# Linear stage of a cross-attention layer: magnitudes for the rounding in PSUM, two VectorE operations per tile, turned rows copied by VectorE, product over three PSUM banks, 16 row buffers

### Which function is being tuned?

```python
def _quant_e4m3(t):
    amax = jnp.max(jnp.abs(t)).astype(jnp.float32)
    scale = jnp.maximum(amax / 448.0, 1e-12)
    return (t.astype(jnp.float32) / scale).astype(jnp.float8_e4m3fn), scale

def _L0_ffn_ref(x, weight):
    w_fp8, w_scale = _quant_e4m3(weight)
    x2d = x.reshape(-1, x.shape[-1])                  # 8192 x 1024
    x_fp8, x_scale = _quant_e4m3(x2d)
    acc = jnp.matmul(x_fp8.astype(f32), w_fp8.T.astype(f32))
    return (acc * (x_scale * w_scale)).astype(jnp.bfloat16).reshape(x.shape)

x = x + _L0_xattn_ref(_layernorm(x), ctx_512, Wq, Wkv_expand, Wout)
x = x + _L0_ffn_ref(_layernorm(x), weight)
```

### What was edited?

VectorE had four operations per tile in half of the tiles (`value_v`, `constant_g`, sum, `rounded`) and three in the others. Now it has three in every tile: the sum (`shifted`), the difference (`rounded`) and the copy of the turned rows (`copy_rt`). ScalarE makes the magnitudes as `Abs(x * a + b)`, times 2^20 - 4, straight into PSUM, and `v` for every tile; no bits are cut from them any more. The four PSUM tensors become one of eight banks: the two products overlap in their middle bank (banks 0 and 1, banks 1 and 2), the turned rows have bank 3 alone, and the two magnitudes have banks 4 to 7. A product runs its unshared half first, then the transposes of the next tile, then the half in the shared bank. The row tiles have 16 buffers, of which 8 are in the space of a matrix of the attention stage, and the first 4 loads start earlier.

```diff
-        ps_s = scope.enter_context(nc.psum_tensor("ps_s", [P, H], F32))
...
+        ps_all = scope.enter_context(nc.psum_tensor("ps_all", [P, 4 * H], F32))
+        ps_s, ps_o, ps_x, ps_p = (ps_all[:, i * H:(i + 1) * H] for i in range(4))
...
-        X2 = 8
-        x2 = [tile_space[:, i, :] for i in range(X2)]
+        X2 = 16
+        x2_m = flat(m_buf).bitcast(F32).rearrange("p (i h) -> p i h", h=H)
+        x2 = [x2_m[:, i, :] for i in range(8)] + [tile_space[:, i, :] for i in range(8)]
...
-        r_ps = [ps_x[:, 0:HALF].bitcast(BF16), ps_p[:, 0:HALF].bitcast(BF16)]
-        y_ps = [ps_s, ps_o]
+        y_ps = [ps_all[:, 0:H], ps_all[:, HALF:HALF + H]]
+        r_ps = ps_all[:, 3 * HALF:4 * HALF].bitcast(BF16)
+        u_ps = [ps_x, ps_p]
...
-            def turn_r(t, e, first):
+            def turn_r(t, e, first=False):
                 pe.wait_ge(r_ready, t + 1)
                 if not first:
-                    pe.wait_ge(rt_ready, t - 1)
-                turn(r_ps[e], r_t[e], r_full, ident_bf)
-
-            def linear(t, e, first, between=lambda: None):
+                    pe.wait_ge(rt_ready, t)
+                turn(r_ps, r_t[e], r_full, ident_bf)
+
+            def linear(t, e, between=None):
                 pe.wait_ge(rt_ready, t + 1)
-                if not first:
-                    pe.wait_ge(y_ready, t - 1)
-                for c in range(CT):
-                    for half in range(2):
-                        cols = slice(half * HALF, (half + 1) * HALF)
+                for k in range(2):
+                    half = k ^ e
+                    cols = slice(half * HALF, (half + 1) * HALF)
+                    if k == 0 and not (isinstance(t, int) and t < 2):
+                        pe.wait_ge(y_ready, t - 1)
+                    if k == 1 and not is_step(t, 0):
+                        pe.wait_ge(y_ready, t)
+                    for c in range(CT):
                         mm = nc.tensor.matmul(y_ps[e][:, cols], rt_t[e][:, c * P:(c + 1) * P], w8_t[:, c, cols],
                                               start=(c == 0), stop=(c == CT - 1))
-                    if c == CT // 2:
+                    if k == 0 and between is not None:
                         between()
                 mm.then_inc(y_full, 1)
...
             with pe.Fori(1, T // 2 - 1) as j:
-                turn_r(2 * j + 1, 1, False)
-                linear(2 * j, 0, False)
-                turn_r(2 * j + 2, 0, False)
-                linear(2 * j + 1, 1, False)
...
+                for e in range(2):
+                    linear(2 * j + e, e, lambda: turn_r(2 * j + e + 1, 1 - e))
...
-            def values(t, i, e, first):
+            def magnitudes(t, i, e, first=False):
 
                 act.wait_ge(got_x1[i], (t - i) * (16 // X2) + 16)
                 if not first:
-                    act.wait_ge(g_done, t - 1)
-                nc.scalar.activation(u_t[e], x2[i], ACT.Identity, bias=quant_b20[:, bass.ds(t, 1)],
+                    act.wait_ge(r_ready, t - 1)
+                nc.scalar.activation(u_ps[e], x2[i], ACT.Abs, bias=quant_b20[:, bass.ds(t, 1)],
                                      scale=quant_a20[:, bass.ds(t, 1)]).then_inc(u_ready, 1)
...
+            def values(t, i, e, first=False):
                 if not first:
-                    act.wait_ge(y_full, t - 1)
-                nc.scalar.activation(rt_t[e], r_ps[e], ACT.Copy).then_inc(rt_ready, 1)
...
+                    act.wait_ge(a_done, t - 1)
+                nc.scalar.activation(v_t[e], x2[i], ACT.Identity, bias=quant_b[:, bass.ds(t, 1)],
+                                     scale=quant_a[:, bass.ds(t, 1)]).then_inc(v_ready, 1)
...
+            AHEAD = 4
...
+            def step2(t, i, first=False):
+                ahead = (i + AHEAD) % X2
+                scaled(t, i % 2, first)
+                magnitudes(t + AHEAD, ahead, ahead % 2)
+                values(t + AHEAD, ahead, ahead % 2)
...
+            def shifted(t, e, first=False):
+
+                dve.wait_ge(v_ready, t + 1)
+                nc.vector.scalar_tensor_tensor(out=a_t[e], in0=u_ps[e], scalar=ROUND_LEAST, in1=v_t[e], op0=ALU.max,
+                                               op1=ALU.add).then_inc(a_done, 1)
 
             def rounded(t, e, first=False):
+
                 dve.wait_ge(a_done, t + 1)
                 if not first:
                     dve.wait_ge(r_full, t - 1)
-                nc.vector.scalar_tensor_tensor(out=r_t[e], in0=g_t[e], scalar=ROUND_LEAST, in1=a_t[e], op0=ALU.max,
+                nc.vector.scalar_tensor_tensor(out=r_t[e], in0=u_ps[e], scalar=ROUND_LEAST, in1=a_t[e], op0=ALU.max,
                                                op1=ALU.subtract).then_inc(r_ready, 1)
...
+            def copy_rt(t, e, first=False):
+                dve.wait_ge(r_full, t + 1)
...
+                    dve.wait_ge(y_full, t - 1)
+                nc.vector.tensor_copy(rt_t[e], r_ps).then_inc(rt_ready, 1)
...
+            def quantise(t, e, first=False):
+                shifted(t + 1, 1 - e)
+                copy_rt(t, e, first)
+                rounded(t + 1, 1 - e)
```

More of the change, by code:

```diff
@@ L47 @@
 ROUND_SHIFT = 2.0 ** 20
+ROUND_UNDER = 2.0 ** 20 - 4.0
 ROUND_UNDER = 2.0 ** 20 - 4.0
@@ L150, in xattn_ffn_kernel @@
         quant_a20, quant_b20 = ident[:, 0:T], ident[:, T:2 * T]
-        ps_s = scope.enter_context(nc.psum_tensor("ps_s", [P, H], F32))
-        ps_o = scope.enter_context(nc.psum_tensor("ps_o", [P, H], F32))
-        ps_x = scope.enter_context(nc.psum_tensor("ps_x", [P, H], F32))
-        ps_p = scope.enter_context(nc.psum_tensor("ps_p", [P, H], F32))
+        ps_all = scope.enter_context(nc.psum_tensor("ps_all", [P, 4 * H], F32))
+        ps_s, ps_o, ps_x, ps_p = (ps_all[:, i * H:(i + 1) * H] for i in range(4))
         def flat(t):
@@ L259, in xattn_ffn_kernel @@
         quant_ready = sem("quant_ready")
-        g_done = sem("g_done")
         a_done = sem("a_done")
-        got_x1 = [sem(f"got_x1_{i}") for i in range(8)]
+        got_x1 = [sem(f"got_x1_{i}") for i in range(16)]
         u_ready = sem("u_ready")
         v_ready = sem("v_ready")
-        v_odd = sem("v_odd")
         r_ready = sem("r_ready")
@@ L271, in xattn_ffn_kernel @@
         sum_ready = sem("sum_ready")
-        out_stored = [sem(f"out_stored{i}") for i in range(8)]
+        out_stored = [sem(f"out_stored{i}") for i in range(16)]
         w8_t = wo_t[:, 0].bitcast(BF16)
         w8_ps = [ps_p[:, 0:HALF].bitcast(BF16), ps_x[:, 0:HALF].bitcast(BF16)]
-        X2 = 8
-        x2 = [tile_space[:, i, :] for i in range(X2)]
+        X2 = 16
+        x2_m = flat(m_buf).bitcast(F32).rearrange("p (i h) -> p i h", h=H)
+        x2 = [x2_m[:, i, :] for i in range(8)] + [tile_space[:, i, :] for i in range(8)]
         flat_n = flat(n_buf)
-        v_t, u_t, g_t, a_t = ([flat_n[:, i * 2048:(i + 1) * 2048].bitcast(F32) for i in (k, k + 1)] for k in (0, 2, 4, 6))
+        v_t, a_t = ([flat_n[:, i * 2048:(i + 1) * 2048].bitcast(F32) for i in (k, k + 1)] for k in (0, 2))
         r_t = [tile_space[:, 10, :].bitcast(BF16)[:, i * H:(i + 1) * H] for i in (0, 1)]
@@ L440, in _, with load_x1, store_out, reload @@
                 batch(sp, b, step, unroll=(b == B - 1))
+            def load_x1(t, i):
+                sp.dma_start(x2[i], x1_dram[bass.ds(t * P, P), :]).then_inc(got_x1[i], 16)
+            def store_out(t, i):
+                sp.wait_ge(sum_ready, t + 1)
+                sp.dma_start(out_rows[bass.ds(t * P, P), :], x2[i]).then_inc(out_stored[i], 16)
+            def reload(q, i):
+                sp.wait_ge(out_stored[i], q * 16 + 16)
+                load_x1((q + 1) * X2 + i, i)
+            sp.wait_ge(s_full, T)
+            for t in range(4):
+                load_x1(t, t)
             sp.wait_ge(x1_ready, T + 1)
             sp.dma_start(x1_dram[(T - 1) * P:T * P, :], x1[(T - 1) % 2]).then_inc(x1_stored[(T - 1) % 2], 16)
-            def load_x1(t, i):
-                sp.dma_start(x2[i], x1_dram[bass.ds(t * P, P), :]).then_inc(got_x1[i], 16)
-            for t in range(2):
+            for t in range(4, 8):
                 load_x1(t, t)
@@ L452, in _ @@
             sp.wait_ge(x1_done, T)
-            for t in range(2, X2):
+            for t in range(8, X2):
                 load_x1(t, t)
-            def store_out(t, i):
-                sp.wait_ge(sum_ready, t + 1)
-                sp.dma_start(out_rows[bass.ds(t * P, P), :], x2[i]).then_inc(out_stored[i], 16)
+            store_out(0, 0)
             with sp.Fori(0, T // X2 - 1) as q:
-                for i in range(X2):
+                for i in range(1, X2):
                     store_out(q * X2 + i, i)
[L463 to L467, removed]
+                    reload(q, i - 1)
+                store_out((q + 1) * X2, 0)
+                reload(q, X2 - 1)
+            for i in range(1, X2):
                 store_out(T - X2 + i, i)
@@ L727, in _ @@
             turn_r(0, 0, True)
-            linear(0, 0, True, lambda: turn_r(1, 1, True))
```

(84 more changed lines are left out.)

### What did one profiled run look like?

How to read it: one execution, slowest core, us unless ns; L and a number is a source line. 1 busy time by engine, 2 the same in 40 slices (tenths; PEclk the granted TensorE clock), 3 DMA queues, 4 the chain that set the end, 5 groups by cost and what they waited for, 6 DMA issues and landing times.

```text
span 1915.1 us, 26202 instructions
## 1 busy us (share of the span) xinstructions
PE 1792.4 (94%) x10346; PEld 852.5 (45%) x10346; DVE 1476.5 (77%) x1872; ACT 722.4 (38%) x675; POOL 232.2 (12%) x144
## 2 busy tenths in 40 slices
PE   7699999999999999999999999999999977778777
PEld 3444454445444544444454445444544433333333
DVE  6766777678766867777777787777776659999997
ACT  6532133223222322332233223322332227777775
POOL 1000000000000000000000000000000204555555
PEclk9899999999999999999999999999999989999999
DMA  9564544544445445554454454445445344555553
GB/s 311 147 173 122 143 86 118 134 124 114 103 126 138 100 111 131 125 112 111 122 126 99 124 134 111 105 127 134 104 99 131 96 131 169 207 200 206 209 203 147
DMA packets 371798, 263.91 MB, mean 138 GB/s; under 512 B 322560, under 2 KB 325120, under 8 KB 371200
## 3 DMA queue, kind: packets, MB, share of 16 engines
q1 hardware_dynamic: 371712, 262.71, 51.3%
HBM read 119.28 MB, written 71.30 MB: 100 GB/s over the span
## 4 chain that ended last, share of the span: by engine, by line
issue 88%; POOL 10%; PE 1%; DVE 0%; POOLq 0%; ACT 0%; DMA 0%; DVEq 0%
POOL tile_space L512 8%; POOL rstd_x L495 1%; POOL rstd L505 0%; DVE amax L987 0%; DMA tile_space<-in_ctx_dram 0%; PE ps_p L552 0%; PE ps_o L552 0%; PE ps_s L552 0%; POOLq L499 0%; POOL amax_all L490 0%; DVE tile_space L981 0%; ACT tile_space L746 0%; PE ps_s L532 0%; ACT wo_t L751 0%; POOLq L511 0%
## 5 line engine op out<-in xcount | busy, mean ns | idle before, releaser
L595 PE MATMUL ps_s<-m_buf,tile_space 128*128 128x512 f16 x3072 | 686.0, 381 | 4.8 <-DVE wo_t L1194 4.8
L595 PE MATMUL ps_o<-n_buf,tile_space 128*128 128x512 f16 x3024 | 671.0, 379 | 0.0
L595 PEld LDWEIGHTS ps_s<-m_buf,tile_space 128*128 128x128 f16 x3072 | 300.2, 98 | 368.4 <-DVE wo_t L1194 5.0
L595 PEld LDWEIGHTS ps_o<-n_buf,tile_space 128*128 128x128 f16 x3024 | 291.8, 98 | 344.2
L495 POOL TENSOR_TENSOR rstd_x<-veps_x,minus_half 128x1 f32<-128x1 f32 x64 | 35.3, 551 | 1427.5 <-DVE veps_x L1038 1427.5
L512 POOL TENSOR_TENSOR tile_space<-tile_space 128x1024 f32<-128x1024 f32 x64 | 179.8, 2809 | 158.3 <-ACT tile_space L922 158.3
L817 ACT ACTIVATE tile_space<-tile_space,neg_mean 128x1024 f32<-128x1024 f32 x63 | 72.4, 1150 | 305.1 <-DVE neg_mean L1095 305.1
L813 ACT ACTIVATE tile_space<-tile_space,score_scale 128x1024 f32<-128x1024 f32 x64 | 73.5, 1148 | 290.0 <-DVE tile_space L1065 290.0
L1069 DVE TENSOR_REDUCE hsum<-tile_space 128x16 f32<-128x1024 f32 x64 | 78.1, 1220 | 77.8 <-ACT tile_space L813 77.8
L809 ACT ACTIVATE tile_space<-tile_space 128x1024 f16<-128x1024 f32 x64 | 67.6, 1057 | 175.5 <-DVE tile_space L1075 175.5
L1025 DVE SCALAR_TENSOR_TENSOR tile_space<-tile_space 128x1024 f16<-128x1024 f32 x64 | 78.4, 1226 | 64.0 <-ACT tile_space L809 64.0
(11 more groups left out here) (171 smaller groups left out, 1867.2 us busy)
## 6 DMA issues: line engine op xcount, KB each, us to landing
tile_space<-in_x_dram SPq DMA_DIRECT2D x128, 512.0 KB, 4.0
x_scratch<-tile_space SPq DMA_DIRECT2D x64, 512.0 KB, 3.0
tile_space<-x_scratch SPq DMA_DIRECT2D x64, 512.0 KB, 3.7
out_dram<-tile_space SPq DMA_DIRECT2D x64, 512.0 KB, 2.8
m_buf<-in_L_xattn_Wq_dram SPq DMA_DIRECT2D x4, 1024.0 KB, 11.1
n_buf<-in_L_xattn_Wout_dram SPq DMA_DIRECT2D x2, 2048.0 KB, 18.4
tile_space<-_L_xattn_Wkv_expand_dram SPq DMA_DIRECT2D x4, 512.0 KB, 10.6
wq_stack<-wo_t SPq DMA_DIRECT2D x8, 256.0 KB, 6.4
```

What stands on the lines that cost most here:

```text
L595: mm = nc.tensor.matmul(to[:, cols], left[:, ls, c * P:(c + 1) * P], right[:, rs, c, cols], start=(c == 0 and i == 0), stop=(c == CT - 1 a ...
```

### How fast was the old version?

| what | value |
|---|---|
| median of 3 runs (lowest, highest) | 1919.92 us (1916.37, 1920.1) |
| profiled execution, its span | 1916.87 us, 1915.1 us |
| PE busy over the span | 1792.4 us (94%) |
| DVE, ACT, POOL busy over the span | 1476.5, 722.4, 232.2 us |
| first and last matmul of the linear stage start | 1583.76 us, last product from 1904.91 us |
| in 1590 to 1910 us: PE, DVE, ACT, POOL busy | 256.02, 310.22, 235.65, 177.91 us of 320.00 |
| in the same stretch: granted TensorE clock, DMA share, rate | 1.00, 0.54, 194 GB/s |

### What happened to the run time?

| | before | after |
|---|---|---|
| median of 4 runs (lowest to highest) | 1918.96 us (1916.37 to 1920.1) | 1844.75 us (1842.7 to 1846.13) |
| profiled execution, its span | 1916.87, 1915.1 us | 1846.13, 1844.3 us |

A forecast was written before the change was run, and what follows sets the result against it. VectorE was taken to bound the linear stage at 5.11 us a tile, then TensorE at 3.91 plus 0.05 for waits: 64 x (5.11 - 3.96) = 74 us less, about 3 us lost at the start, giving 1849 us, range 1840 to 1868.

The forecast's parts named there:

- VectorE bounds the stage, at 5.11 us a tile: Linear stage before the change: VectorE busy for all 10.22 us of two tiles, so it sets 5.11 us a tile.
- The two operations that go are 2.84 us a tile: VectorE's two tensor_scalar operations: the constant, 1.59 us every tile, and the value, 2.50 us every second, together 2.84 us.
- TensorE becomes the bound at 3.91 us a tile: Linear stage after the change: 0.46 us from transpose to product plus 3.45 us to the next product, 3.91 us a tile.
- ScalarE, forecast at no more than 3.69 us a tile: ScalarE after the change: two full passes of 1.23 us and a scaling no longer than that, at most 3.69 us.
- 0.05 us a tile for waits on the shared bank and on the copy: TensorE's pace after the change: an allowance of 0.05 us a tile for waits on the shared bank and the copy.
- about 0.9 us to spare: Shared bank: scaling must end before the next product's second half, about 2.2 us later, leaving ScalarE some 0.9 us.
- The copy on VectorE takes at most 1.28 us: Copy of the turned rows, new on VectorE: upper bound 1.28 us, taken from a like operation with a PSUM operand.
- About 3 us lost at the start of the stage: Start of the linear stage: the first tile passes more operations in a row, losing about 3 us of the gain.
- The strongest way to the other side, transpose, copy and product in a line (5.36 us a tile): Single bank for turned rows lines them up: 0.46 + 1.28 + 3.62 = 5.36 us a tile, ending at 1936 us.

### Why was the prediction right, and where its terms were off?

The main cause of the measured 74.2 us: in the kernel before, VectorE's two tensor_scalar operations per pair of tiles that met GpSimd's addition stood still until it ended, 2.62 us instead of 0.69 to 0.81. With GpSimd's addition cut to one column, the old program ended at 1841.55 us, as fast as the changed one. The change has no such operation: its two remaining rounding operations and its copy read PSUM, and in the profile they run beside the addition without a standstill (the rounding operations take 1.21 to 1.23 us and the copy 0.69 us in all 64 tiles). TensorE, at 3.90 us a tile, then sets the pace.

- **VectorE bounds the stage, at 5.11 us a tile: right, but not by the length of its operations.** It was the bound because it stood still behind GpSimd. After the change it is busy for 76% of a stretch of 102 us.
- **The two operations that go are 2.84 us a tile: right as a sum, wrong as a reading.** The forecast took means of 1.59 us (each tile) and 2.50 us (each second tile) for the price of operations. With GpSimd's addition cut to one column they took 0.69 and 0.81 us, 1.10 us a tile; 1.74 us was waiting for GpSimd. The total did not suffer, since it went from the old pace to TensorE's. But somebody who had cut, by the same reading, some other operation from VectorE would have expected the wrong gain.
- **TensorE becomes the bound at 3.91 us a tile: right.** The trace has 3.90. With two of the 16 matmuls of each tile left out, the time fell by another 28 us, so nothing else holds the pace. ScalarE, forecast at no more than 3.69 us a tile and just below TensorE, took 3.55 us in three operations.
- **0.05 us a tile for waits on the shared bank and on the copy: they did not come.** That is 3 us of the sum. In the tiles looked at, the scaling ends 0.78 to 0.86 us ahead of the half that needs its bank (forecast: about 0.9 us to spare), the copy about 0.8 us ahead of its product.
- **The copy on VectorE takes at most 1.28 us: it took 0.69.** The bound was safe, but VectorE was by this not "just below" TensorE. The Trainium skill, on the page "VectorE: DVE Perf Modes" in the section "The perf-mode tier table", gives copies with a PSUM operand up to twice the base rate; the trace agrees, with 0.69 us for the bf16 copy beside 1.22 us for an operation on as many f32 elements.
- **About 3 us lost at the start of the stage: this failed.** From VectorE's last operation on the last product of the attention stage to the first weights of the linear one it took 14.71 us before and 14.77 after; in the row of first operations ScalarE's pass for the values (1.23 us) replaces VectorE's constant (0.70), but the copy takes 0.69 us in place of ScalarE's 1.02.
- **The strongest way to the other side, transpose, copy and product in a line (5.36 us a tile): it did not happen,** because the transposes stand in the middle of a product, and 1.7 us of product cover the copy.

Without the allowance for waits and the loss at the start, of 3 us each, the sum would have been 77 us, against 73.0 in the profiles. The rest is that one pace was taken for all 64 tiles: the first and last ones ran off it, so that the stage before took 324.81 us instead of 64 x 5.11 = 327.0, and the one after 251.77 instead of 64 x 3.90 = 249.6. That the forecast of 1849 us came within 5 us of the measured time is therefore partly luck: two allowances for something that did not come, 6 us together, stood in for about 4 us that the first and last tiles did take from the gain.

Of the parts of the change, the new arithmetic and the move of the copy belong together: with the copy back on ScalarE the kernel took 1869.56 us. Within the new arithmetic, it is not shown by a run whether taking the two tensor_scalar operations away would have been enough with the magnitudes left in SBUF: one rounding operation of the kernel before, with both tensors in SBUF, also stood still behind an addition (3.03 us instead of 1.21, shown at the end), so the standstill may have moved on to those. The step from 8 to 16 buffers gave nothing; with 8 it took 1843.53 us. The overlapping product tensors make room in PSUM for the magnitudes; they were not tried by themselves, since the eight banks are full without them.

### What carries over to other kernels?

When the mean of a simple elementwise operation is two or three times that of another of the same size, look at the shortest and the longest of its instructions in the timeline, and at what the neighbouring engine does meanwhile: the operation may be cheap and only badly met. An operation that has to wait for GpSimd is priced by what is left of GpSimd's instruction when it starts, so moving it within its own engine's order can be worth as much as removing it: one tensor_scalar added to the changed kernel cost nothing after the copy (1843.23 us) and 29 us more ahead of it (1872.49 us). Before crediting a gain to fewer operations, take the other engine's work away once and see what the old program does.

### What did the runs show of the hardware?

VectorE's tensor_scalar from SBUF to SBUF (f32, and uint32 for the constant) and GpSimd's addition do not share, they take turns. In the kernel before and in the two kernels with a tensor_scalar added to the change, every such operation that started beside a running addition ended 0.54 to 0.57 us after the addition, whether it had started 0.07 us or 1.7 us into it; the addition kept its 2.13 us in both kernels with the added one. The Trainium skill bears on this on the page "SBUF — State Buffer" in the section "Who interferes with whom": whichever of the two starts first holds a shared pair of ports for its whole instruction, and tensor_scalar can be of the kind that needs the pair. The trace agrees for the case of GpSimd first.

A scalar_tensor_tensor with both tensors in SBUF stood still too. In the kernel before it started beside a running addition only once, near the end of the stage, where no tensor_scalar came ahead of it:

```profile
1896.70 3.16 POOL L512 TENSOR_TENSOR tile_space<-tile_space 128x1024 f32<-128x1024 f32 x1 [2.24 <-ACT tile_space L922]
...
1897.92 3.03 DVE L1298 SCALAR_TENSOR_TENSOR tile_space<-n_buf 128x1024 bf16<-128x1024 f32 x1
```

It took 3.03 us instead of 1.21 and ended 1.09 us after the addition (1900.95 after 1899.86). In the changed kernel this operation has one tensor in PSUM, runs partly beside the addition in 61 of 64 tiles, and never takes more than 1.23 us.

The hindrance went the other way too. GpSimd's addition took 2.13 us in all tiles of the changed kernel, but 2.57 and 3.17 us in two adjacent tiles of the kernel before, where VectorE's scalar_tensor_tensor operations have both tensors in SBUF. The longer one (from 1743.42 us) overlaps 1.18 us of such an operation, which started ahead of it, and is 1.04 us longer; the last three additions of that kernel, with none beside them, took 2.12 to 2.13 us. After the change the same operation with one tensor in PSUM runs beside the addition and costs it nothing. The same section of the Trainium skill's page "SBUF — State Buffer" says that a VectorE operation with two SBUF inputs contends with a GpSimd operation that reads SBUF, and that one with at most one SBUF input does not, unless it is in a mode that uses both ports; the trace agrees. That it is the place of the operand and nothing else of the change, in either direction, was not isolated by a run.
